# Routed experts: adding transfers that wait for the slot two back, with four result buffers

### What does this kernel compute?

```
x = x + layernorm(attention(layernorm(x)))
n = layernorm(x)
aff = sigmoid(n @ wa)                      # 16 experts
topk_p, topk_i = top_k(aff, 2); topk_p /= sum(topk_p)
y_e = w2_e( gelu(n @ g_e + gb_e) * (n @ w1_e + b1_e) ) + b2_e
routed = sum over the two chosen e of topk_p * y_e
x = x + layernorm(n + shared(n) + routed)
```

### What was edited?

An adding transfer waits for the slot two back always, and for its predecessor only where the expert changes. A fourth row of `tab` holds for each slot the count that the predecessor's semaphore must have: 16 higher where the expert changes. GpSimd reads it into a register and waits on it; a one-element add on GpSimd follows. The result buffers and their semaphores become four, `xgl` moves to make room, and ScalarE's first `yo` waits for `xg_dve`. Spare rows become two blocks of 128, taken in turn by the slot's parity; both are written ahead in `Z` and `XN`. The diff, cut to its core:

```diff
-    XN = nc.dram_tensor("xn_scratch", [NT * 128 + 128, D], F32, kind="Internal").ap()
+    XN = nc.dram_tensor("xn_scratch", [NT * 128 + 256, D], F32, kind="Internal").ap()
-    Z = nc.dram_tensor("z_scratch", [NT * 128 + 128, D], F32, kind="Internal").ap()
+    Z = nc.dram_tensor("z_scratch", [NT * 128 + 256, D], F32, kind="Internal").ap()
...
-        yo = wst[:, 0:1536].rearrange("p (a b) -> p a b", a=3)
+        yo = wst[:, 0:2048].rearrange("p (a b) -> p a b", a=4)
...
                         for v in (Z, XN):
-                            e.dma_start(rows_of(v, NT), zs[:, 0, :]).then_inc(d_zs[0], 16)
+                            for pad in (NT, NT + 1):
+                                e.dma_start(rows_of(v, pad), zs[:, 0, :]).then_inc(d_zs[0], 16)
...
                 elif kind == "rdown":                                   # ScalarE
-                    o = n % 3
+                    o = n % 4
                     w.wait_ge(rdown_pe, n + 1)
-                    if n >= 3:
-                        w.wait_ge(d_ys[o], 16 * (n // 3))
+                    if n >= 4:
+                        w.wait_ge(d_ys[o], 16 * (n // 4))
+                    w.wait_ge(xg_dve, 1)
                     w.wait_ge(d_pl[n >= 8], 16)
...
+            w.wait_ge(io_pool, 2)
+            e.tensor_scalar(nd[:, :, 1], nd[:, :, 1], 255, NT * 128, ALU.bitwise_and, ALU.bitwise_or).then_inc(nd_dve, 1)
...
                     e.tensor_copy(tab[0:1, 2, :], fg).then_inc(route_dve, 1)
+                    e.scalar_tensor_tensor(tab[0:1, 3, 1:80], fg[:, 1:80], 16.0, vb[0:1, 1:80], ALU.mult, ALU.add).then_inc(route_dve, 1)
...
-            e.iota(nd[:, :, 1], pattern=[[1, 128]], base=NT * 128, channel_multiplier=0).then_inc(io_pool, 1)
+            e.iota(nd[:, :, 1], pattern=[[1, 128]], base=0, channel_multiplier=128).then_inc(io_pool, 1)
...
                 elif kind == "rdown":                                   # GpSimd
-                    o = n % 3
-                    w.wait_ge(yo_act, n + 1)
-                    if n:
-                        w.wait_ge(d_ys[(n - 1) % 3], 16 * ((n - 1) // 3 + 1))
+                    o = n % 4
+                    if n >= 2:
+                        w.wait_ge(d_ys[(n - 2) % 4], 16 * ((n - 2) // 4 + 1))
+                    if n >= 5:
+                        landed = e.value_load(tab[0:1, 3, n:n + 1], min_val=16, max_val=16 * NS)
+                        e.wait_ge(d_ys[(n - 1) % 4], landed)
+                        e.tensor_tensor(vb[0:1, 84 + n:85 + n], vb[0:1, 1:2], vb[0:1, 2:3], ALU.add)
+                    elif n:
+                        w.wait_ge(d_ys[(n - 1) % 4], 16)
                     else:
...
+                    w.wait_ge(yo_act, n + 1)
                     e.indirect_dma_start(Z, bass.IndirectOffsetOnAxis(ap=pl[:, n, 1:2], axis=0), yo[:, o, :], None,
                                          compute_op=ALU.add).then_inc(d_ys[o], 16)
```

More of the change, by code:

```diff
@@ L816, in program @@
             xg = sb2("xg", [128, 2, 512], F32R)
-            xgl = over("xgl", [128, 2, 512], low + 6144, F32R)
+            xgl = over("xgl", [128, 2, 512], low + 8192, F32R)
             xs = sb2("xs", [128, 4, 512])
@@ L834, in program @@
             pos = sb2("pos", [128, 2, NT], I32)
-            tab = sb2("tab", [1, 3, 80], I32)
+            tab = sb2("tab", [1, 4, 80], I32)
+            vb = sb2("vb", [1, 168])
             ohs = sb2("ohs", [48, 80])
@@ L871, in xbuf @@
             return xt[:, g % 2 if g < GB else (g - GB) % 2, :, :]
-        comb_dve, wd_pool, m_dve, up_pool = sem("comb_dve"), sem("wd_pool"), sem("m_dve"), sem("up_pool")
-        rank_pe, cnt_pe, rank_dve, route_dve = sem("rank_pe"), sem("cnt_pe"), sem("rank_dve"), sem("route_dve")
+        comb_dve, nd_dve, m_dve, up_pool = sem("comb_dve"), sem("nd_dve"), sem("m_dve"), sem("up_pool")
+        rank_pe, rank_dve, route_dve = sem("rank_pe"), sem("rank_dve"), sem("route_dve")
         d_b, b_act, b_dve = sem("d_b"), sem("b_act"), sem("b_dve")
@@ L881, in program @@
         d_zs, d_zi = sems("d_zs", 3), sem("d_zi")
-        d_wr, d_xr2, d_ys = sems("d_wr", NSLOT), sems("d_xr2", 4), sems("d_ys", 3)
+        d_wr, d_xr2, d_ys = sems("d_wr", NSLOT), sems("d_xr2", 4), sems("d_ys", 4)
         take_pe, xg_act, xg_dve, ohj_dve = sem("take_pe"), sem("xg_act"), sem("xg_dve"), sem("ohj_dve")
@@ L1165, in _ @@
             w.wait_ge(io_pool, 3)
+            w.wait_ge(nd_dve, 1)
             e.dma_start(PL.rearrange("(n p) c -> n p c", p=128), nd[:, :, :]).then_inc(d_zi, 16)
@@ L1194, in fetch_w @@
                 if j < NS:
-                    w.wait_ge(route_dve, 9)
+                    w.wait_ge(route_dve, 10)
                     if j >= NSLOT:
@@ L1240, in _ @@
                 elif kind == "fz":
-                    for i in range(3):
-                        w.wait_ge(d_ys[i], 16 * len(range(i, NS, 3)))
+                    for i in range(4):
+                        w.wait_ge(d_ys[i], 16 * len(range(i, NS, 4)))
                     p = PAIR[n]
@@ L1759, in route @@
                     e.tensor_copy(rk, bank[PM.bank["route", 0]][:, :]).then_inc(rank_dve, 1)
-                    w.wait_ge(cnt_pe, 1)
+                    w.wait_ge(rank_pe, 2)
                     e.tensor_copy(ca, bank[PM.bank["count"]][:, :]).then_inc(rank_dve, 1)
@@ L1801, in route @@
                     tend = ta
-                    w.wait_ge(io_pool, 7)
+                    w.wait_ge(io_pool, 8)
                     c3 = v3(cmp_[:, 0:1280])
@@ L1886, in _ @@
                     if t >= 3:
-                        w.wait_ge(d_zs[t % 3], 16 * (t // 3 + 2 * (t % 3 == 0)))
+                        w.wait_ge(d_zs[t % 3], 16 * (t // 3 + 4 * (t % 3 == 0)))
                     w.wait_ge(d_rows[t % 4], 16 * (t // 4 + 1))
@@ L1899, in _ @@
                         for i in range(3):
-                            w.wait_ge(d_zs[i], 16 * (len(range(i, N1, 3)) + 2 * (i == 0)))
+                            w.wait_ge(d_zs[i], 16 * (len(range(i, N1, 3)) + 4 * (i == 0)))
                     e.tensor_tensor(xgl[:, q, :], bank[PM.bank[step]][:, :], xg[:, q, :], ALU.subtract).then_inc(xg_dve, 1)
-                    w.wait_ge(route_dve, 9)
+                    w.wait_ge(route_dve, 10)
                     place = e.value_load(tab[0:1, 1, n:n + 1], min_val=0, max_val=NSLOT - 1)
@@ L2006, in _ @@
             w.wait_ge(io_pool, 6)
+            e.iota(vb[0:1, 1:81], pattern=[[16, 20], [0, 4]], base=0, channel_multiplier=0,
+                   allow_small_or_imprecise_dtypes=True).then_inc(io_pool, 1)
+            w.wait_ge(io_pool, 7)
             e.iota(io[:, 0:1280], pattern=[[1, 80], [0, E]], base=0, channel_multiplier=0,
@@ L2037, in _ @@
                     if n == 0:
-                        w.wait_ge(d_zs[0], 16 * 3)
+                        w.wait_ge(d_zs[0], 16 * 5)
                         for j in range(4):
@@ L2231, in _ @@
                     e.matmul(bank[PM.bank[step]][:, :], upper[:, :], mb_[:, :], start=True, stop=True).then_inc(rank_pe, 1)
-                    e.matmul(bank[PM.bank["count"]][:, :], one_b[:, :], mb_[:, :], start=True, stop=True).then_inc(cnt_pe, 1)
+                    e.matmul(bank[PM.bank["count"]][:, :], one_b[:, :], mb_[:, :], start=True, stop=True).then_inc(rank_pe, 1)
                 elif kind == "up":
```

### Where does the old version spend its time?

One profiled execution on the slowest core, in us unless ns is written; L12 is line 12 of the kernel. 1 busy time (PEld: TensorE's weight loads), 2 busy tenths in 40 slices (PEclk: granted clock), 3 DMA queues, 4 the chain that ended last, 5 costly groups with the idle time before them and its releaser, 6 DMA issues. The chain is left out here.

```text
span 1737.2 us, 24376 instructions
## 1 busy us (share of the span) xinstructions
PE 1491.1 (86%) x7002; PEld 1017.0 (59%) x7003; DVE 1028.1 (59%) x2073; ACT 975.5 (56%) x2423; POOL 541.1 (31%) x753
## 2 busy tenths in 40 slices
PE   4698998999898989987798538999998999999995
PEld 3454655556565656643577326766665666666774
DVE  4656676676767677665446301276565666666267
ACT  2677676777867677776431001176565666666233
POOL 2022232323222232322220670034343444443124
PEclk8698989989898998977899858999999999999998
DMA  5443564555455464543537121556755566554676
GB/s 163 68 75 50 104 154 87 142 97 118 102 111 137 85 147 83 129 89 131 192 119 259 25 56 54 130 128 146 223 138 137 122 158 127 123 128 79 181 280 248
DMA packets 115675, 222.60 MB, mean 128 GB/s; under 512 B 26389, under 2 KB 52582, under 8 KB 111656
## 3 DMA queue, kind: packets, MB, share of 16 engines
q1 hardware_dynamic: 95800, 179.56, 39.2%
q0 software_dynamic: 19744, 41.50, 12.9%
HBM read 219.28 MB, written 71.97 MB: 168 GB/s over the span
## 5 line engine op out<-in xcount | busy, mean ns | idle before, releaser
L1576 DVE TENSOR_REDUCE mr<-bank 128x1 f32<-128x512 f32 (+3 forms) x352 | 214.7, 631 | 112.4 <-PE bank L2140 110.9
L1329 ACT ACTIVATE bank<-bank,mr 128x384 f32<-128x384 f32 (+3 forms) x512 | 256.6, 505 | 40.0 <-DVE mr L1576 39.9
L1346 ACT ACTIVATE P<-bank 128x512 f32<-128x512 f32 x320 | 183.3, 597 | 108.7 <-PE bank L2154 107.0
L2069 PE MATMUL bank<-cut,xg 128*128 128x512 f32 x632 | 210.1, 414 | 6.1 <-DVE cut L1907 4.7
L2138 PE MATMUL bank<-Ks,Qs 96*128 96x384 f32 (+3 forms) x512 | 175.0, 412 | 44.6 <-ACT P L1346 18.2
L2052 POOL DMA_INDIRECT z_scratch<-wst,pl x79 | 126.3, 1599 | 271.1 <-ACT wst L1478 211.2
L1907 DVE TENSOR_TENSOR cut<-ring,cut 128x512 fp32r<-128x512 f32 x316 | 199.4, 691 | 15.4 <-ACT cut L1458 10.9
L2069 PE MATMUL bank<-xt,ws 128*128 128x512 f32 x768 | 186.0, 400 | 6.7 <-issue 5.7
L1971 POOL TENSOR_SCALAR_AFFINE_SELECT P<-P 128x256 f32<-128x256 f32 (+1 forms) x192 | 93.3, 487 | 279.0 <-ACT P L1346 276.4
L1458 ACT ACTIVATE cut<-ring 128x512 fp32r x316 | 173.5, 628 | 11.8 <-DMA ring<-in_w 10.0
L2154 PE MATMUL bank<-Qs,Ks 98*128 98x512 f32 x320 | 153.0, 516 | 25.2 <-ACT P L1346 12.0
(11 more groups left out here) (230 smaller groups left out, 2605.0 us busy)
## 6 DMA issues: line engine op xcount, KB each, us to landing
ring<-in_w SPq DMA_DIRECT2D x79, 1024.0 KB
ring<-in_w SPq DMA_DIRECT2D x79, 512.0 KB
Qs<-st SPq DMA_DIRECT2D x192, 128.0 KB, 4.7
xt<-xt_scratch SPq DMA_DIRECT2D x32, 512.0 KB
xt_scratch<-xt SPq DMA_DIRECT2D x30, 512.0 KB, 5.5
xin<-in_x SPq DMA_DIRECT2D x8, 1024.0 KB, 6.5
rd<-rt_scratch SPq DMA_DIRECT2D x64, 128.0 KB, 2.6
xf<-x_scratch SPq DMA_DIRECT2D x8, 1024.0 KB, 11.9
```

What stands on the lines that cost most here:

```text
L1329: m = e.activation(ps[:, o * k:o * k + k], ps[:, o * k:o * k + k], ACT.Exp, scale=-1.0, bias=mr[:, G % 2, c:c + 1], accum_out=se[:, G % 2, ...
L1346: e.activation(Pt[:, p, :], bank[PA.bank[step]][:, :], ACT.Exp, scale=-1.0).then_inc(s_exp, 1)
L1576: e.tensor_reduce(mr[:, G % 2, 0:16].rearrange("p (h i) -> p h i", i=4)[:, h:h + n, i:i + 1], bank[PA.bank["max", b, p, j]][:, 0:n * k].re ...
L2069: m = e.matmul(ps, lhs(a_, k), rhs(b_, k), start=first and k == 0 and j == 0, stop=last and k == n - 1 and j == 2)
```

### What were the times without the change?

| what | before |
|---|---|
| median of 3 runs | 1746.23 us (1737.77 to 1747.53) |
| profiled execution, its own time | 1739.45 us |
| its span | 1737.2 us |
| TensorE matmul (PE) busy | 1491.1 us, 86% |
| VectorE (DVE) busy | 1028.1 us, 59% |
| ScalarE (ACT) busy | 975.5 us, 56% |
| GpSimd (POOL) busy | 541.1 us, 31% |
| chain that ended last: transfers `z_scratch<-wst,pl` | 20% of the span |
| the same chain: PE at line 2069 | 11% |

### Did it help?

The kernel now needs 1.8% less time.

| | before | after |
|---|---|---|
| median | 1746.31 us, 10 runs (1737.77 to 1750.20) | 1714.13 us, 9 runs (1703.05 to 1720.69) |
| ratio to before, 95% interval | | 0.9824 [0.9797, 0.9850] |
| profiled execution's span | 1737.2 us | 1711.6 us |

The kernel became 32.2 us faster by the medians and 25.6 us by the two profiled executions; that of before is one of the faster runs of its kernel.

A forecast was written before the change was run, and what follows sets the result against it. The prediction took the routed experts to be held by adding transfers run one at a time, every 6.23 us; 78 x (6.23 - 5.65) = 45 us off gave 1701 us, 8 times in 10 between 1684 and 1722.

The forecast's parts named there:

- the forecast cause: Routed experts: adding transfers no longer wait for their predecessor within the same expert, so two can be in flight; 45 us off.
- the transfers would stop setting the pace: Routed experts: with two adding transfers in flight, one can start about every 2.9 us, so they no longer set the pace.
- a 5.73 us period: Adding transfers before the change, undisturbed: 4.97 us from start to landing, then about 0.7 us until the next starts.
- The term of the sum: Routed experts: 78 x (6.23 - 5.65) = 45 us off the end, as everything after this stage starts from its last slot.
- 5.65 us for the slot afterwards: Routed experts after the change: about 5.65 us a slot, as some slots still wait for expert weights.
- The early part: Ahead of the routed experts: two additional blocks of spare rows and extra routing work come where other work is longer.
- The fourth buffer: Routed experts: a fourth result buffer absorbs late landings and the waits left at the 15 or so expert changes.
- GpSimd's table read and add: Per routed-expert slot: they cost nothing on the path, as GpSimd has some 2.8 us idle in each.
- TensorE came next: Routed experts: TensorE sets the pace after the transfers, at 5.38 or 5.60 us a slot as read from the profile.
- The strongest way to a slower kernel: Overlapping adding transfers disturb each other and weight fetches, starts every 6.5 us: 21 us more, 1767 us; slower: chance 0.03.

### Why the prediction came out as it did

**The main cause found was not the one forecast.** The change was forecast to gain 45 us because transfers need no longer wait for their predecessor. It gained 32.2 us, and the larger part of that does not need the forecast cause. It comes from a line that the forecast passed over: GpSimd's wait for the landing of the predecessor now stands ahead of its wait for ScalarE's buffer, not behind it. With this order alone, in the kernel before and with every transfer still waiting for its predecessor, the time fell from 1744.58 to 1721.07 us, 23.5 us. With the changed kernel made to wait for every predecessor the order is worth 24.4 us (1756.85 against 1732.49). Each adding transfer started 0.77 us after the landing it waited for in the old order and 0.27 us in the new one; GpSimd waited for a landing 74 times in the run with the order alone.

**On top of the new order the removed wait is worth 18 us, not 45.** The changed kernel that still waits for every predecessor took 1732.49 us, the changed kernel 1714.13. Both causes shorten the same chain of transfers, so the worth of one depends on the other. The removed wait with the old order was not tried; by itself it may be worth more than 18 us. Both together gave 42.7 us (1756.85 to 1714.13). That the transfers would stop setting the pace was right: in most slots they then follow ScalarE's write of the buffer, 0.97 us behind its start and 0.28 us behind its end. But with the shorter step a serial chain of 4.9 + 0.27 = 5.2 us already runs under TensorE's bare slot of 5.36 us where nothing disturbs it. By this reckoning the removed wait saves there only what late landings cost, those of 7 to 9 us.

**The step that failed in reading the profile** was to count the 0.7 us between a landing and the next start as a fixed part of a 5.73 us period. It was the price of the order of the two waits: 0.77 us in the old order, 0.27 us in the new. The profile of the kernel before even names a wrong cause for it; it puts 211.2 us of GpSimd's idle time before the transfers down to ScalarE's buffer write:

```profile
its engine sat idle before it (us, times) until:
  ACT wst L1478: 211.2, 64
  DMA z_scratch<-wst,pl: 60.0, 15
```

```profile
1388.31 0.69 ACT L1478 ACTIVATE wst<-bank,pl 128x512 f32<-128x512 f32 x1 [2.74 <-DMA z_scratch<-wst,pl]
...
1399.37 0.69 ACT L1478 ACTIVATE wst<-bank,pl 128x512 f32<-128x512 f32 x1 [1.69 <-DMA z_scratch<-wst,pl]
```

Such a write begins at the same landing, which frees its buffer, and takes 0.69 us, so it ends just where the next transfer starts. Counted from the first slot, though, the write that ends at 1400.06 us is the 42nd and the transfer that starts there the 40th. The 40th write had ended at 1389.00 us, so that transfer's buffer had been full for 11.06 us.

**The term of the sum was mis-sized.** The gain was worked out as 78 steps from 6.23 us down to 5.65. That took the pace before from the transfers' own starts, 6.23 us each, and held that everything afterwards starts from the last of them. TensorE went through the slots at 467.1 / 78 = 5.99 us and the transfers fell behind: the last one started 1635.7 - 1613.6 = 22.1 us after TensorE's last product, while TensorE went on with the shared experts. From TensorE's last product to the end it was 123.6 us before and 124.3 after, and TensorE was busy for 26.8 of the 27 us from 1613 to 1640 before. So those 22 us cost next to nothing before and could not be won. With 5.99 and the measured 5.56 the term is 78 x 0.43 = 33 us, not 45; 5.65 us for the slot afterwards was close. That the time still came within 13 us of the 1701 us forecast owes something to luck: the order of the waits, which had no term of its own in the sum, gave much of what the removed wait did not.

**The early part was not free.** The spare rows and the routing were forecast to cost nothing, as other work there is longer. The stage began 6.8 us later. The DMA queue stood for the spare-row numbers, which VectorE now finishes, and a 3 MB copy behind it left 7.8 us later; VectorE waited 11.1 us for stores that were in flight with this copy, and the routing behind that wait came late. With the copy issued ahead of the numbers the wait was gone, the routing was on time again (44.2 us from a fixed mark, GpSimd's write of the token numbers, against 52.3 after and 44.0 before) and the kernel took 1708.68 us, though the gain of 5.4 us in the time is itself hardly clear of the noise. With the second block of spare rows stored later, only 2.3 us came back.

**The fourth buffer brought nothing that the runs can show.** With three buffers and the relaxed wait the time was 1715.82 us and ScalarE never waited for a buffer. With four buffers, every wait and the old order it was 1756.85, above the kernel before: 8 us of that are the late routing (from the fixed mark to TensorE's first product with the second weights 238.1 us, 230.1 before). In that run TensorE waits 90.0 us in all for gathered rows, against 13.8 before; their transfers stand on GpSimd's queue behind the serial ones, and ScalarE's wait for a buffer is down to 12.6 us. So the hold had moved from the buffers to the gathers. The fourth buffer was not taken out alone in that setting.

**What held.** GpSimd's table read and add cost nothing on the path: where the transfers follow ScalarE, GpSimd was still idle for 1.8 us ahead of each. TensorE came next, at 5.36 us in a bare slot (5.38 was read before), with expert changes on top. The strongest way to a slower kernel, overlapping transfers that disturb each other until starts come every 6.5 us, did not occur: they came every 5.54 us.

The parts, added one after another in this order: +12.3 us for the layout, the buffers and the late routing (1756.85 against 1744.58 before), -24.4 for the order of the waits, -18.4 for the removed wait: -30.5 us, against -32.2 measured, with medians of before between 1744.58 and 1748.62 us. Added in another order the last two could come out differently. Seen from the other end, the one moved line alone brought the kernel before to 1721.07 us, and the whole change to 1714.13.

What the wait that stays at the expert changes protects was not tried. The Trainium skill, in DMA: Bandwidth & Descriptors, Rules for kernel authors, says that an accumulating transfer reads its destination and writes it later and that a write landing in between is lost. No run here shows that.

### What carries over to other kernels?

In a serial chain, measure the step from a landing to the next start, not only the transfer: half a microsecond in each of 79 slots was worth 23.5 us by itself, and letting the transfers overlap another 18.4 us on top of it. Where such a transfer has two waits, try the order that puts the wait which ends last first; a line that a diff moves in passing deserves a term of its own. Take the pace of a stage from the engine that hands on to the next stage, and when a store on a shared queue gets a new wait, look at what stands behind it.

### What did the runs show of the hardware?

The same two waits ahead of the same indirect transfer of GpSimd, one of them long fulfilled, gave 0.77 us from landing to start in one order and 0.27 us in the other, in both settings tried. The trace tells where each wait sat. In the kernel before, 75 of the 79 transfer instructions hold the wait for ScalarE's buffer, which is written first, and the landing is awaited by a wait instruction of its own, behind which some 0.73 us pass as "issue". With the order turned round, 74 of the 79 transfer instructions hold the wait for the landing themselves. In the changed kernel 74 hold the wait for ScalarE's buffer, and where that ended last the transfer started 0.28 us behind the write. So in these runs the wait that ended last cost about half a microsecond more as an instruction of its own than on the transfer.

What fills the 0.73 us the profile does not say; the cause inside the engine stays open. The Trainium skill, in Perfetto Trace Analysis, DMA Instruction — SWDGE (GPSIMD), has such an instruction decoded and put into a wait queue before its semaphores are met. A transfer that holds the landing's wait and starts 0.27 us behind it would agree with that, and one that gets there only behind a separate wait instruction would explain the 0.77 us; no run here shows the decoding itself.
